# A four-layer graph network on one core: the last LayerNorm moved into the edge pass

### What is the reference?

```
h = relu(layernorm(x))
feat = concat(h[src], edge_attr)            # 128 + 3 features
m = gelu(feat @ W1 + b1) @ W2 + b2          # per edge
x2 = h + segment_sum(m, dst)
x = x + (x2 - mean) * rsqrt(var + 1e-5) * gamma + beta
```

### What does the change do?

The edge pass takes over what stood behind it. VectorE calculates the moments of a group right behind its bn_stats (age 10), ScalarE takes the root at age 11 and at once runs a Gelu on one column, VectorE makes scale and shift at age 12, ScalarE normalizes at age 13 (Identity), VectorE multiplies by gamma and adds h at age 14, and ScalarE stores the group to the output at age 15. y_rows, its reload, the whole-array LayerNorm, and GpSimd's part behind the pass go. The loops of TensorE, ScalarE and VectorE in this pass have 12 steps (LONG) in place of 4. The helpers that it now calls, window_moments, window_scales, root_window and norm_window, are as they were.

```diff
@@ -233,7 +233,8 @@
         no_edge_p = beside[:, 2 * P + NB:2 * P + 2 * NB]
         share_p = [beside[:, 3 * P + i * TILES * CAPS:3 * P + (i + 1) * TILES * CAPS] for i in range(2)]
         caps_p = ps_c[:, 0:GROUP * CAPS]
-        ga_p = beside[:, 0:P]
+        ga_p = beside[:, P:2 * P]
+        scaled_p = ps_c[:, :].rearrange("p (t f) -> p t f", f=P)
 
 
         plain_sums = (ps_sum[0], ps_sum[1], ps_u[0], ps_u[1])
@@ -249,8 +250,6 @@
         tables = {p: nc.dram_tensor(f"table{p}", [NB * P, P], fp32, kind="Internal").ap() for p in GATHERS}
         row_offsets = nc.dram_tensor("row_offsets", [1, FAR_ROWS], i32, kind="Internal").ap()
         hot_rows = nc.dram_tensor("hot_rows", [STEPS, P, 2 * TILES * P], bf16, kind="Internal").ap()
-        y_rows = nc.dram_tensor("y_rows", [P, NB * P], fp32, kind="Internal").ap()\
-            .rearrange("p (b f) -> p b f", f=P)
         z_rows = nc.dram_tensor("z_rows", [CHUNKS, P, TILES * P], fp32, kind="Internal").ap()
 
 
@@ -333,10 +332,6 @@
         row_copied = sem("row_copied")
         row_mm = sem("row_mm")
         h_in = [sem(f"h_in{q}") for q in range(PIECES)]
-        y_in = [sem(f"y_in{i}") for i in range(4)]
-        out_scaled = sem("out_scaled")
-        out_ready = sem("out_ready")
-        stored = sem("stored")
         root_in = sem("root_in")
         root_out = sem("root_out")
         moments_ready = sem("moments_ready")
@@ -573,6 +568,7 @@
         sign_rows = less_rows[:, PIECE * DST_ROWS:(PIECE + GROUP) * DST_ROWS]
         sign_shift = dinv[:, :]
         half_rows = small[:, 7, 1:2]
+        gelu_first = small[:, 7, 2:3]
 
         SIGN_GROUPS = [q for q in range(GROUPS - 1) if q % 2]
 
@@ -596,11 +592,6 @@
         PART_ORDER = [iq for iq in SPLIT_ORDER if iq[0] < 2]
 
         CUTS = [(g, min(g + 4, GROUPS)) for g in range(0, GROUPS, 4)]
-
-        assert len(CUTS) == len(y_in)
-
-        VECTOR_NORMS = (3, 7, 11, 12)
-        SCALAR_NORMS = [g for g in range(GROUPS) if g not in VECTOR_NORMS]
 
         NORMED = [0, GROUPS, GROUPS + NORM_GROUPS, 2 * GROUPS + NORM_GROUPS]
 
@@ -777,14 +768,6 @@
                         free(keys_left[j])
 
             sp.wait_ge(rows_stored, 16 * WINDOWS * 4)
-            for i, (g0, g1) in enumerate(CUTS):
-                b0, b1 = g0 * GROUP, min(g1 * GROUP, BLOCKS)
-                sp.dma_start(x[:, b0:b1, :], y_rows[:, b0:b1, :]).then_inc(y_in[i], 16)
-            for g0, g1 in CUTS:
-                sp.wait_ge(out_ready, g1)
-                sp.dma_start(out.rearrange("p (b f) -> p b f", f=P)[:, g0 * GROUP:g1 * GROUP, :],
-                             acc[:, g0 * GROUP:g1 * GROUP, :]).then_inc(stored, 16)
-            sp.wait_ge(stored, 16 * len(CUTS))
 
 
         @block.gpsimd
@@ -887,11 +870,6 @@
                           .then_inc(rows_in[c % slots], 16)
                 if p == CAPS1:
                     messages(2, messages(1))
-
-            for g in range(GROUPS):
-                pool.wait_ge(out_scaled, g + 1)
-                at = slice(g * GROUP, (g + 1) * GROUP)
-                nc.gpsimd.tensor_tensor(acc[:, at, :], acc[:, at, :], h[:, at, :], ALU.add).then_inc(out_ready, 1)
 
         @block.tensor
         def _(pe):
@@ -1044,7 +1022,7 @@
                         turn(s, 3, 6)
                     if on(k, 8) and have(8):
                         multiply(s, 3, 8, WO)
-                over_steps(pe, ENGINE.PE, body, 8, reach=2)
+                over_steps(pe, ENGINE.PE, body, 8, LONG, reach=2)
 
             plain_pass(CONV1, 0, W1)
             plain_pass(CONV2, 1, W2)
@@ -1358,6 +1336,7 @@
             plain_pass(MEAN, 2)
             norm_groups(h, x, ACT.Relu, 0, GROUPS)
 
+            nc.scalar.activation(gelu_first, half_rows, ACT.Copy)
             act.sem_inc(attr_t_ready, STEPS * EDGE)
             act.sem_inc(msg_ready, STEPS)
             G = STEPS * EDGE
@@ -1380,14 +1359,15 @@
                 if on(k, 7) and have(7):
                     copy_turned(s, 3, 7)
                 if on(k, 11) and have(11):
-                    store_window(s, y_rows[:, blocks_at(act, s, 11, chunk), :], win_y, win_out,
-                                 s.back(11) + (3 * STEPS + UNROLL))
-            over_steps(act, ENGINE.Activation, body, 11)
-            norm_rows(x, acc, groups=0)
-            for g in SCALAR_NORMS:
-                act.wait_ge(y_in[g // 4], 16)
-                norm_group(x, acc, ACT.Identity, g)
-
+                    root_window(s, 2, 11)
+                    nc.scalar.activation(gelu_first, gelu_first, ACT.Gelu)
+                if on(k, 13) and have(13):
+                    act.wait_ge(win_rows_ready, s.back(13) + 2 * STEPS)
+                    norm_window(s, 2, 13, win_y, blocks_at(act, s, 13, chunk), ACT.Identity)
+                if on(k, 15) and have(15):
+                    store_window(s, out.rearrange("p (b f) -> p b f", f=P)[:, blocks_at(act, s, 15, chunk), :],
+                                 win_rows, win_rows_ready, s.back(15) + (2 * STEPS + UNROLL))
+            over_steps(act, ENGINE.Activation, body, 15, LONG)
 
         @block.vector
         def _(dve):
@@ -1909,6 +1889,7 @@
             dve.wait_ge(blocks_normed, NORMED[3])
             bo_p, bt_p = ps_c[:, 0:P], ps_c[:, P:2 * P]
             V.tensor_copy(bo_p, BO[:, :])
+            V.tensor_copy(ga_p, GA[:, :])
             link(V.tensor_copy(bt_p, BT[:, :]))
             for b in range(NB):
                 last = V.scalar_tensor_tensor(out=x[:, b, :], in0=bo_p, scalar=deg[:, b:b + 1],
@@ -1942,33 +1923,23 @@
                                     ALU.mult))
                 if on(k, 10) and have(10):
                     win = blocks_at(dve, s, 10, chunk)
-                    dve.wait_ge(rows_stored, s.back(10).in_rounds(16, 16 * WINDOWS * 3))
+                    dve.wait_ge(win_normed, s.back(10) + 2 * STEPS)
                     V.tensor_tensor(win_y, x[:, win, :], product_of(s, 3, 10), ALU.add)\
                      .then_inc(win_out, UNROLL)
-                    dve.wait_ge(win_out, s.back(10) + (STEPS * 3 + UNROLL))
-                    V.memset(small[:, 7, 0:1], 0.0)
-                    for t in range(GROUP):
-                        last = V.bn_stats(stats[:, win, :][:, t, :], win_y[:, t, :])
-                    last.then_inc(win_counted, UNROLL)
-                    dve.wait_ge(win_counted, s.back(10) + (STEPS * 2 + UNROLL))
-            over_steps(dve, ENGINE.DVE, edge_body, 10)
+                    window_moments(s, 3, 2, 10, win_y)
+                if on(k, 12) and have(12):
+                    window_scales(s, 2, 12, blocks_at(dve, s, 12, chunk))
+                if on(k, 14) and have(14):
+                    at = s.back(14)
+                    win = blocks_at(dve, s, 14, chunk)
+                    dve.wait_ge(win_normed, at + (2 * STEPS + UNROLL))
+                    V.tensor_tensor(scaled_p, win_h, ga_p.unsqueeze(1).to_broadcast([P, GROUP, P]), ALU.mult)\
+                     .then_inc(win_biased, UNROLL)
+                    dve.wait_ge(win_biased, at + (3 * STEPS + UNROLL))
+                    dve.wait_ge(rows_stored, at.in_rounds(16, 16 * WINDOWS * 3))
+                    V.tensor_tensor(win_rows, scaled_p, h[:, win, :], ALU.add).then_inc(win_rows_ready, UNROLL)
+            over_steps(dve, ENGINE.DVE, edge_body, 14, LONG)
             dve.wait_ge(step_added, STEPS * (EDGE + 1))
-            V.tensor_copy(ga_p, GA[:, :])
-            layernorm(0, NB)
-            dve.wait_ge(moments_ready, norms[0])
-            for g in range(GROUPS):
-                if g in VECTOR_NORMS:
-                    dve.wait_ge(y_in[g // 4], 16)
-                    for t in range(GROUP):
-                        b = g * GROUP + t
-                        last = V.tensor_scalar(acc[:, b, :], x[:, b, :], small[:, 3, b:b + 1],
-                                               small[:, 4, b:b + 1], ALU.mult, ALU.add)
-                    link(last)
-                else:
-                    dve.wait_ge(blocks_normed, NORMED[3] + SCALAR_NORMS.index(g) + 1)
-                at = slice(g * GROUP, (g + 1) * GROUP)
-                V.tensor_tensor(acc[:, at, :], acc[:, at, :],
-                                ga_p.unsqueeze(1).to_broadcast([P, GROUP, P]), ALU.mult).then_inc(out_scaled, 1)
 
 
 def kernel(**inputs):
```

### What does the profiler show before the change?

How to read it: one execution, slowest core, us unless ns; L and a number is a source line. 1 busy time by engine, 2 the same in 40 slices (tenths; PEclk the granted TensorE clock), 3 DMA queues, 4 the chain that set the end, 5 groups by cost and what they waited for, 6 DMA issues and landing times. The chain is left out here.

```text
span 6084.9 us, 132842 instructions
## 1 busy us (share of the span) xinstructions
PE 3866.0 (64%) x27584; PEld 3365.5 (55%) x27585; DVE 3708.6 (61%) x9095; ACT 1655.0 (27%) x4119; POOL 4524.4 (74%) x5173
## 2 busy tenths in 40 slices
PE   2555555555555477776789989946666665666664
PEld 2454445454444365565578878845555553555543
DVE  5333333566666677777887787765555555555555
ACT  2000000121212333333455565531111113222222
POOL 6777777777777677777778888857777775777775
PEclk9766666666667688888899999977777776888887
DMA  3222222222222355555578778832222221222222
GB/s 125 71 69 72 69 71 69 65 69 71 71 71 70 109 176 172 173 175 170 175 244 250 247 227 249 252 98 71 69 72 71 69 72 51 72 72 74 70 72 95
DMA packets 457674, 700.86 MB, mean 115 GB/s; under 512 B 94081, under 2 KB 214286, under 8 KB 456546
## 3 DMA queue, kind: packets, MB, share of 16 engines
q0 software_dynamic: 126192, 260.30, 16.6%
q10 hardware_dynamic: 210816, 255.92, 12.9%
q1 hardware_dynamic: 120434, 182.52, 9.4%
HBM read 506.20 MB, written 189.53 MB: 114 GB/s over the span
## 5 line engine op out<-in xcount | busy, mean ns | idle before, releaser
L884 POOL DMA_INDIRECT u_parts<-table,src x3096 | 2921.2, 944 | 1050.4 <-issue 942.9
L960 PE MATMUL ps_sum<-u_parts,onehot 128*128 x2928 | 649.8, 393 | 693.2 <-SPq L733 566.7
L1513 DVE SCALAR_TENSOR_TENSOR onehot<-dst,minus_row,beside 128x512 f32<-128x512 f32 x1100 | 817.5, 744 | 368.9 <-issue 283.8
L960 PEld LDWEIGHTS ps_sum<-u_parts,onehot 128*128 128x128 f32 x2928 | 573.1, 291 | 768.7 <-issue 767.5
L884 POOL DMA_INDIRECT ring<-table,src x774 | 737.9, 953 | 266.5 <-issue 233.6
L960 PEld LDWEIGHTS ps_sum<-msg,onehot 128*128 128x128 f32 x4896 | 685.8, 211 | 302.0 <-issue 152.2
L960 PE MATMUL ps_u<-u_parts,onehot 128*128 x2928 | 537.3, 345 | 479.0 <-SPq L733 417.3
L960 PE MATMUL ps_sum<-msg,onehot 128*128 128x128 f32 x4896 | 745.1, 300 | 125.1 <-DVE msg L531 95.6
L960 PEld LDWEIGHTS ps_u<-u_parts,onehot 128*128 128x128 f32 x2928 | 477.1, 248 | 527.2 <-issue 526.6
L1820 DVE TENSOR_TENSOR zu<-ps_u,ring 128x512 f32<-128x512 f32 x732 | 503.1, 687 | 338.9 <-SPq L733 162.5
L1038 PE MATMUL ps_u<-WE_attr,attr_t 128*128 128x512 f32 x488 | 316.0, 735 | 327.4 <-ACT attr_t L1370 327.4
(11 more groups left out here) (216 smaller groups left out, 6452.1 us busy)
## 6 DMA issues: line engine op xcount, KB each, us to landing
ring<-z_rows SPq DMA_DIRECT2D x392, 256.0 KB, 3.7
ring<-table SPq DMA_DIRECT2D x4096, 0.5 KB
hot_rows<-hots ACTq DMA_DIRECT2D x244, 256.0 KB
hots<-hot_rows ACTq DMA_DIRECT2D x244, 256.0 KB, 3.5
z_rows<-ring SPq DMA_DIRECT2D x196, 256.0 KB
u_parts<-table,src POOLq DMA_INDIRECT x3096
table<-hots ACTq DMA_DIRECT2D x122, 256.0 KB
wide<-hot_rows ACTq DMA_DIRECT2D x122, 256.0 KB, 3.5
```

What stands on the lines that cost most here:

```text
L884: nc.gpsimd.indirect_dma_start(out=slot(p, c % slots)[:, t * P:(t + 1) * P], out_offset=None, in_=tables[p], in_offset=bass.IndirectOffset ...
L960: last = nc.tensor.matmul(sums[k % len(sums)][:, 0:P], lhsT=(onehot[:, k % HOTS, :, :] if hots_of is None else hots_of)[:, t, :], rhs=rows ...
L1513: V.scalar_tensor_tensor(out=buffers[k % len(buffers)], in0=per_row(dst[:, ds(chunk * TILES, TILES)], [P, TILES, P]), scalar=minus_row0[:, ...
```

### How fast was the old version?

| what | value |
|---|---|
| time, median of 3 | 6088.65 us (6085.26 to 6089.01) |
| profiled execution, its time | 6086.58 us |
| profiled execution, its span | 6084.9 us |
| busy share of the span | PE 64%, VectorE 61%, ScalarE 27%, GpSimd 74% |
| gathers (3096 indirect DMAs into u_parts) | mean 944 ns, 0.30 us of issue between |
| edge pass, first zu to last | 5102.65 to 6035.75 us |
| busy in 5102 to 6037, 935 us | PE 646.1, VectorE 525.0, ScalarE 231.5, GpSimd 699.8 us; granted clock 0.83 |
| granted clock in 5519.3 to 5521.6 and in 5523.5 to 5529.5 | 0.50 and 1.00 |
| end of the last bn_stats | 6045.4 us |
| 6045.0 to 6084.9, 39.9 us | PE 0, VectorE 21.9, ScalarE 15.5, GpSimd 16.3 us |
| waits in 5100 to 6037 | Gelu for zu 404.3 us; zu for ps_u 194.6; attr_t for issue 101.3; gathers for issue only, 226.9 |

### Faster or slower?

Slower: a run takes 2.1% more time than it did.

The changed kernel took 6213.73 us (6211.35 to 6218.38) against 6086.62 us (6083.78 to 6089.01) for the kernel before: ratio 1.021, 95% interval 1.0199 to 1.0221, 127 us more. Its profiled execution spans 6212.4 us, 127.5 more than the span of before.

What follows compares the result with a forecast made beforehand. The prediction took the edge pass's consumer ring, hardly faster than the gathers, as the bound: 19.25 against 15.3 us a window gives 233 us more, less 27 for the tail and 15 for slack: 6275 us, range 6165 to 6355.

Steps and rivals of the forecast that it cites:

- one ring per window of four steps: Edge pass: VectorE's window work holds up zu, zu the Gelu, then ScalarE's following work, attr_t and TensorE; additions lie on it.
- VectorE's block: Edge-pass window work on VectorE: grows by 1.16 us of moment arithmetic and 1.5 for two large operations, together 2.7.
- hardly faster than the gathers: Edge pass: consumers' shown window took 14.8 us against the gathers' 15.3, so added window work soon moves the end.
- loads and roots: ScalarE in each edge window: two table loads at 1.28 us and about 0.2 each root, 3.0 us more.
- the loop starts that go: Edge pass: twelve-step loops remove two of three loop starts, 1.87 us of ScalarE issue each, saving 1.25 a window.
- The starting point: Edge pass before the change: the shown window, from one zu to the zu four steps on, took 14.8 us.
- 19.25 us: Edge-pass window after the change: 14.8 + 2.7 + 3.0 - 1.25, against 15.3, giving 233 us more over 59 windows.
- the norm on ScalarE: ScalarE in the edge pass: the normalization was taken as mostly hidden, with no time added for it.
- Slack: Edge pass: some 15 us taken off the net +206 for slack the consumers had.
- The tail: Behind the last bn_stats: 39.5 us before, about 12 needed after, so 27 us come back.
- The rival: Edge pass: straight-line code keeps windows within the gathers' 15.3 us and gains the whole tail, 6062 us; faster had 0.07.

### Why was the prediction right, and where its terms were off?

The forecast was slower, 6275 us in a range of 6165 to 6355; measured were 6213.7, against 6086.6 before. Direction, mechanism and range held; the excess was 127 us and not 186.

**The main cause.** Work that stood once behind the pass now stands on a ring of waits in each of its 61 windows, 1.8 us of it on VectorE and 1.1 on ScalarE, and that comes to far more than the 23.3 us that the end of the kernel gives back. In the edge pass the four computing engines form one ring per window of four steps: VectorE's block of window work, the zu behind it, the Gelu, what else ScalarE has in its in-order queue, attr_t, and TensorE. The change lengthens VectorE's block and puts a root and two table loads ahead of attr_t. TensorE's wait for attr_t grew from 305 to 452 us, and the pass from 933.1 to 1083.6 us. With the root and both loads left out the changed kernel took 6099.7 us (114 less); with so much of VectorE's new work left out that its block was back at nearly its old length (5.45 us, 5.39 before) 6142.2 (71.5 less); the two loads added to the old kernel alone, at the same four-step loops, made it 83.5 us slower. So the loads are the largest part, VectorE's work the second.

**That there was no room.** The prediction took the consumers of the gathers to be hardly faster than the gathers. That holds: with the 12-step loops alone the old kernel took 6085.3 against 6085.9 us, and the zu then waited 124.8 us for landed rows. In the changed kernel the gathers wait 111.5 us for the consumers instead.

**Table loads and loop starts: one term, not two.** The prediction added 3.0 us for loads and roots and took off 1.25 for the loop starts that go, 1.75 net. They overlap: while ScalarE's engine loads tables, its queue reads the chunk numbers of the next round. From the Gelu to attr_t there were 2.98 us before and 4.05 after, in windows with and without a loop start the same: 1.1 net. In the opposite direction, with the loads left out, TensorE's idle time fell by 2.7 and 2.9 us in two windows of three, and by 0.3 in the one with the loop start. The Trainium skill, "Advanced Engine Details and Errata", section "Sequencer Loop", says that further engine instructions can be read and queued while a control instruction runs. The rows here show the two going on side by side: ScalarE's queue read the chunk numbers from 5641.0 us on, for 2.15 us, while table loads ran on its engine (5640.82 to 5643.62).

**VectorE's block: 2.7 us forecast, 1.8 measured.** From zu to zu across it there were 5.32 us before (the same with the loads alone added). After, there are 6.92 to 6.99 in two windows of three and 7.40 in the third, 7.1 in the mean. The operations take what was forecast, 1.2 us the arithmetic and 1.6 the two large ones with the wait between. But the old block had waits of 0.33, 0.50 and 0.19 us in it (ahead of wide, ahead of the addition of x, and behind bn_stats), and most of these are gone:

```profile
5526.39 0.69 DVE L1940 TENSOR_TENSOR wide<-acc,beside 128x512 f32<-128x512 f32 x1 [0.33 <-DVE acc L1528]
...
5527.58 0.69 DVE L1946 TENSOR_TENSOR hots<-x,ps_b 128x512 f32<-128x512 f32 x1 [0.50 <-DVE wide L1940]
```

With four-step loops in the changed kernel waits of 0.33 and 0.24 are back in every window, and the block is 7.4 us. That is a good half of the 36.6 us that the longer loops are worth in the changed kernel (it took 6250.4 with four-step loops); ScalarE's issue, to which the forecast had put them, has almost no part in it.

**The starting point.** The forecast took 14.8 us for a window of before; that was one of the shorter ones. Their mean is 15.35 (ps_u started at 5303.89 and, seven windows on, at 5411.37). Put together, 15.35 + 1.1 + 1.8 is 18.25, and three windows of the changed kernel in a row take 54.6 us, 18.2 each (5316.40 to 5371.00), where 19.25 was forecast. So nothing is left over for the norm on ScalarE: it stayed hidden, as forecast.

**Slack, taken off twice.** The forecast set its 19.25 us against 15.3 and not against its own 14.8, which is 0.5 us a window or some 30 us for slack, and then took off 15 for slack once more. From the fourth window on the old kernel took 15.63 us for each of 57, 0.28 over the 15.35, so the slack was 16 us. Too much slack hid part of the excess of the other terms: they stood for 4.45 us a window where 2.85 came, about 95 us too many, and the total was only 61 over. So far the closeness of the total was luck.

**The tail.** 27 us were to come back, 23.3 did. From the last bn_stats there are 10 us left, less than the 12 forecast, but the last bn_stats comes later behind the last zu, 15.8 us in place of 9.7, since the last groups pass through root, table loads and norm one after another.

**The rival** (a window still fits into the gathers' time, 6062 us) didn't come: even with no table load in the pass the kernel took 6099.7 us.

### What carries over to other kernels?

Work that is moved from behind a loop into it is free only where it stands off the ring of waits; on the ring it costs its length in every round. If a table must be changed inside a loop, put the load behind the operation that the next engine waits for: loading the Gelu table behind attr_t, not right behind the root, won 66 us of the 127. Loads and the reading of loop values can cover each other on one engine, so their prices must not be added or taken off singly. And what is taken out of the ring doesn't come back in full where TensorE's clock changes with it: a VectorE block shorter by 1.65 us made the window only 1.15 us shorter. The Trainium skill, "ScalarE: Activation LUTs", section "Table sets: the hidden batching unit", advises to batch calls by table set; the 114 us that the loads and roots cost here agree.

### What did the runs show of the hardware?

- A table load took 1.28 us and the root behind it began 0.02 us later (5604.43 + 1.28, 5605.73). The Trainium skill, "ScalarE: Activation LUTs", section "What ACT_TABLE_LOAD costs", has 1283 ns and a drain of about 1380 ns besides. The load agrees; the drain doesn't show here, and the measurement decides.
- ScalarE's queue reads registers for the next loop round in the shadow of its engine's table loads: without loads TensorE idled 7.2 us at a loop start and 4.4 to 5.1 elsewhere; with them 7.5 at a loop start and 7.4 to 7.8 elsewhere.
- TensorE came back at half its clock (2.07 us for a pair that takes 1.02 at the full one) behind idle times of 4.4 to 7.9 us alike, so the longer idle time did not raise the price of the pair itself: both kernels paid it in the windows shown. How long the half clock lasts behind the pair differs from window to window: the granted clock in the 3 us behind it was 0.50 or 0.86 in two windows of the old kernel, 0.84, 0.50 and 0.69 in three of the changed one, and the stretch from the zu of that pair to the next was 3.7 us in the mean in both. With the loads alone added to the old kernel, where it was 0.50 in both windows read, that stretch took 4.3 us. The granted clock over the pass was 0.78, and 0.83 before.
